# Loads reordered at the start and at a stage turn, sums ahead of low parts, and another last product in a fused mixing, attention and feed-forward kernel

**Profile.** The page is one execution under the profiler, slowest core; times in us unless marked ns, Lnnn a source line. Parts: engine busy times, 40 slices in busy tenths (PEclk is TensorE's granted clock), DMA queues, the critical chain, the costliest instruction groups (busy, mean ns, idle before and its releaser), DMA issues.

```text
span 1143.8 us, 21448 instructions
## 1 busy us (share of the span) xinstructions
PE 1126.4 (98%) x8619; PEld 948.0 (83%) x8619; DVE 926.5 (81%) x1741; ACT 357.8 (31%) x662; POOL 54.1 (5%) x24
## 2 busy tenths in 40 slices
PE   6999999999999999999999999999999999999998
PEld 5888888888888888888888888788888888888887
DVE  5989878879879789798798799888767777867775
ACT  4334333333332342433433334323222211122210
POOL 0000000000000000000000000110000022221112
PEclk9999999999999999999999999999999999999999
DMA  8414205115125024034033177875549923333312
GB/s 253 150 56 150 83 28 167 66 41 160 60 65 161 34 92 158 11 111 139 21 111 130 45 274 266 332 226 171 183 131 337 353 86 104 97 116 115 98 37 93
DMA packets 99812, 151.81 MB, mean 133 GB/s; under 512 B 7426, under 2 KB 84354, under 8 KB 97026
## 3 DMA queue, kind: packets, MB, share of 16 engines
q1 hardware_dynamic: 98706, 135.76, 36.6%
q10 hardware_dynamic: 1008, 14.68, 3.1%
HBM read 95.88 MB, written 54.54 MB: 132 GB/s over the span
## 4 chain that ended last, share of the span: by engine, by line
PE 95%; DMA 2%; DVE 1%; SPq 1%; issue 0%; ACT 0%; DVEq 0%; ACTq 0%
PE psum L921 46%; PE psum L996 25%; PE psum L1014 5%; PE psum L904 3%; PE psum L873 2%; PE psum L889 2%; PE psum L1048 2%; PE psum L1030 2%; DMA f_raw<-y_scratch 2%; PE psum L262 2%; PE psum L933 2%; PE psum L882 1%; PE psum L1032 1%; PE psum L945 1%; PE psum L898 1%; DMA m_x<-in_x 0%
## 5 line engine op out<-in xcount | busy, mean ns | idle before, releaser
L921 PE MATMUL psum<-z,w_hi 128*128 128x512 f32 x1536 | 481.6, 395 | 0.0
L921 PEld LDWEIGHTS psum<-z,w_hi 128*128 128x128 f32 x1536 | 282.5, 188 | 55.7 <-issue 0.4
L921 PE MATMUL psum<-z,w_lo 128*128 128x512 f32 x768 | 300.3, 391 | 0.0
L996 PE MATMUL psum<-f_wform,f_act_hi 128*128 128x512 f32 (+1 forms) x912 | 280.9, 390 | 2.1 <-DVE f_act_lo L1436 2.1
L996 PEld LDWEIGHTS psum<-f_wform,f_act_hi 128*128 128x128 f32 x912 | 168.9, 189 | 35.7 <-DVE f_act_lo L1436 2.5
L996 PE MATMUL psum<-f_wform,f_act_lo 128*128 128x512 f32 (+1 forms) x456 | 176.6, 387 | 0.0
L921 PEld LDWEIGHTS psum<-z,w_lo 128*128 128x128 f32 x768 | 144.0, 188 | 31.8
L996 PEld LDWEIGHTS psum<-f_wform,f_act_lo 128*128 128x128 f32 x456 | 86.0, 189 | 17.8
L848 POOL TENSOR_TENSOR f_xn<-f_x,_bbase 128x1024 f32<-128x1024 f32 x16 | 50.6, 3161 | 1011.8 <-DVE f_x L1486 681.3
L1183 ACT ACTIVATE f_act_hi<-f_act_sum 128x512 fp32r<-128x512 f32 x64 | 40.4, 632 | 119.4 <-DVE f_act_sum L1430 45.3
L1183 ACT ACTIVATE f_act_hi<-f_raw 128x512 fp32r<-128x512 f32 x56 | 33.6, 626 | 105.5 <-DVE f_raw L1518 65.1
(11 more groups left out here) (170 smaller groups left out, 1481.4 us busy)
## 6 DMA issues: line engine op xcount, KB each, us to landing
w_forms<-f_prep_lo SPq DMA_DIRECT2D x16, 896.0 KB, 5.3
f_wform<-w_forms SPq DMA_DIRECT2D x7, 2048.0 KB, 13.3
f_wform<-w_forms ACTq DMA_DIRECT2D x7, 2048.0 KB, 17.0
w_st<-in_wqkvT SPq DMA_DIRECT2D x7, 1536.0 KB, 6.4
w_forms<-f_prep_hi SPq DMA_DIRECT2D x16, 640.0 KB, 6.4
m_x<-in_x SPq DMA_DIRECT2D x16, 512.0 KB, 4.0
y_scratch<-a_ysb SPq DMA_DIRECT2D x32, 256.0 KB, 2.9
f_raw<-y_scratch SPq DMA_DIRECT2D x8, 1024.0 KB, 6.1
```

Source lines behind the costliest of these rows:

```text
L921: mm = pe.matmul(dst, w[:, c, x, :], zs, start=(c == 0 and i == 0), stop=(c == KC - 1 and i == 2))
L996: mm = pe.matmul((prod_bank[i], bank[0])[part][:, cols], a[:, c, :], wform[i][:, w, c, cols], start=(i < 4 and c == 0 and n == 0), stop=(c ...
```

**Starting point.**

| what | value |
| --- | --- |
| measured time, median of 3 | 1147.35 us (1146.01 to 1151.09) |
| the profiled execution's own time | 1145.63 us |
| its span in the profile | 1143.8 us |
| TensorE busy | 1126.4 us, 98% of the span |
| VectorE busy | 926.5 us, 81% |
| ScalarE busy | 357.8 us, 31% |
| GpSimd busy | 54.1 us, 5% |
| load of y for group 1 | issued at 715.03 us, landed 20.24 us later |
| loads of forms 4, 5 and 6 (2 MB each) | issued from 712.59 us on; landed after 8.8, 13.3 and 18.6 us |

**Task.**

```python
h   = gelu(gelu(cond @ W0 + b0) @ W1 + b1)
att = softmax(h @ W2 + b2)                                   # 32 x 8
z   = einsum('boi,bih->boh', einsum('bk,koi->boi', att, weight), x) + att @ bias_k
q, k, v = split(z @ w_attn.T)                                # 32 heads of 32, rope on q and k
y   = softmax(causal(q @ k.T / sqrt(32))) @ v                # per batch, 64 positions
y  += gate * softmax(q @ ak.T / sqrt(1024)) @ av             # ak, av: 10 adapter rows through w_attn
x1  = x + y @ w_proj.T
c   = grouped_conv1d(x1, taps=9, groups=4) + cond @ c_weight.T + fside
base   = c @ W_base.T + b_base                               # 1024 -> 1024
h, rw  = c @ A (8 experts, rank 16), softmax of the two highest router logits
out = x1 + base + 2 * sum over the two experts of rw * h @ B
```

**Modification.** Five places are edited. At the start x of pair 4 is loaded ahead of the three broadcasts of the bias, x of pair 5 ahead of Q's weights and x of pair 6 right behind them, all ahead of the ten constants; the load of x into a buffer waits until the pair before it in that buffer is mixed. VectorE's wait for the constants moves to the first rotation that reads them. The low part of pair 14 moves from ahead of the adapter sums to behind them. At the turn to the groups y of group 1 is loaded ahead of form 6, and VectorE and ScalarE make the parts of group 1 ahead of the first output blocks and of the last copy of y. In the last group product 4 (into bank A, halved) is made last instead of product 6 (into bank B), row 2 is finished before it, and three quarter-size or half-size stores of the first row stand at the end.

```diff
@@ -216,8 +216,12 @@
                 Sync.load_x(sp, i)
             sp.wait_ge(aggb_out, 16)
             for u in range(1, NU):
+                if u == 1:
+                    Sync.load_x(sp, NX)
                 sp.dma_start(aggb[u][:], aggb_dram[:, u * UT:(u + 1) * UT].broadcast_to([P, UT])).then_inc(aggb_in[u], 16)
+            Sync.load_x(sp, NX + 1)
             Sync.load_w(sp, Q_)
+            Sync.load_x(sp, NX + 2)
 
     class Tensor:
 
@@ -640,12 +644,11 @@
         @block.sync
         def _(sp):
             mix_sync.begin(sp)
-            mix_sync.load_x(sp, 4)
             for dst, src in ((wte[:, 0:KC * NA], "wteT"), (cosT[:], "cos"), (sinT[:], "sin"), (mask[:], "mask"), (ident[:], "ident"),
                              (gate[:], "gate"), (asel[:], "asel"), (amask[:], "amask"), (afold[:], "afold"), (alow[:], "alow")):
                 sp.dma_start(dst, d[src]).then_inc(consts, 16)
             mix_sync.load_w(sp, V_)
-            for i in range(5, NP):
+            for i in range(UP + 3, NP):
                 mix_sync.load_x(sp, i)
             sp.wait_ge(z_mm, NP)
             for dst, src in ((iota, "iota"), (bbase, "bbase"), (toep, "toep")):
@@ -738,8 +741,10 @@
                     early(u)
                 if n == NG * NU - 1:
                     sp.wait_ge(mm_done[V_], NU * NG)
-                    for i in range(4, NPROD):
-                        load_form(i)
+                    load_form(4)
+                    load_form(5)
+                    load_y(1)
+                    load_form(6)
                 if not first(g, u):
                     store_y(*((g, u - 1) if u else (g - 1, NU - 1)))
 
@@ -778,7 +783,8 @@
                 if G >= 1:
                     put_aside(G - 1, 0)
                     put_aside(G - 1, 1)
-                load_y(G + 1)
+                if G >= 1:
+                    load_y(G + 1)
                 load_x(G + 1, 1)
                 if G == 0:
                     store_y(NG - 1, NU - 1)
@@ -808,21 +814,26 @@
                 if G < 2 * NJ - 2:
                     spread(2 * (G - NJ + 2))
                     spread(2 * (G - NJ + 2) + 1)
-                store_out(G, 0)
+                if G < 2 * NJ - 1:
+                    store_out(G, 0)
 
             for G in range(NJ - 1):
                 proj_group(G)
             turn_group()
             for G in range(NJ, 2 * NJ):
                 ffn_group(G)
-            for part in range(2):
-                cols = slice(HALF // 2 * part, HALF // 2 * (part + 1))
-                sp.wait_ge(row2_set, 2 * NJ + part)
-                sp.dma_start(out[NB - 2:NB].rearrange("b c (s n) -> (b c) s n", s=2)[:, :, cols],
-                             x1[:, 1, :].rearrange("p (s n) -> p s n", s=2)[:, :, cols]).then_inc(stored[1], 16)
+            def store_columns(done, cols):
+                sp.wait_ge(row1_set, 2 * (2 * NJ - 1) + done)
+                sp.dma_start(out[NB - 4:NB - 2, :, cols].rearrange("b c l -> (b c) l"), x1[:, 0, cols]
+                             ).then_inc(stored[0], 16)
+
+            store_columns(1, slice(HALF, L))
+            store_out(2 * NJ - 1, 1)
+            store_columns(2, slice(0, HALF // 2))
+            store_columns(3, slice(HALF // 2, HALF))
             sp.wait_ge(y_out, 16 * NG * NU)
-            sp.wait_ge(stored[0], 16 * NJ)
-            sp.wait_ge(stored[1], 16 * (NJ + 1))
+            sp.wait_ge(stored[0], 16 * (NJ + 2))
+            sp.wait_ge(stored[1], 16 * NJ)
 
         @block.gpsimd
         def _(pool):
@@ -988,7 +999,10 @@
                     pe.wait_ge(u22_set, G + 1)
                 if i == 6:
                     pe.wait_ge(w12_set, G + 1)
-                parts = 2 if G == 2 * NJ - 1 and prod_bank[i] is bB else 1
+                halved = G == 2 * NJ - 1 and prod_bank[i] is bA
+                if halved and i == 0:
+                    pe.wait_ge(conv_set, 2 * NP)
+                parts = 2 if halved else 1
                 for part in range(parts):
                     cols = slice(HALF // parts * part, HALF // parts * (part + 1))
                     for c in range(KH):
@@ -996,7 +1010,7 @@
                             mm = pe.matmul((prod_bank[i], bank[0])[part][:, cols], a[:, c, :], wform[i][:, w, c, cols],
                                            start=(i < 4 and c == 0 and n == 0), stop=(c == KH - 1 and n == 2),
                                            skip_group_check=True)
-                    if part == parts - 1 or i == NPROD - 1:
+                    if part == parts - 1 or i == 4:
                         mm.then_inc(prod, 1)
 
             def convolve(p):
@@ -1041,7 +1055,7 @@
                 tr.then_inc(hw_tr, 1)
 
             def low_rank(G, dst, t, part):
-                dsts = (dst[:, 0:HALF // 2], bank[0][:, HALF // 2:HALF]) if G == 2 * NJ - 1 and dst is bB else (dst[:],)
+                dsts = (dst[:, 0:HALF // 2], bank[0][:, HALF // 2:HALF]) if G == 2 * NJ - 1 and dst is bA else (dst[:],)
                 for n, to in enumerate(dsts):
                     cols = slice(HALF // len(dsts) * n, HALF // len(dsts) * (n + 1))
                     for h, w in split_passes(hwThi, hwTlo, loraBhi, loraBlo):
@@ -1097,7 +1111,8 @@
                     turn_hidden(G)
                 if NJ <= G < 2 * NJ - 1:
                     convolve(2 * (G - NJ + 1))
-                product(G, 4)
+                if G < 2 * NJ - 1:
+                    product(G, 4)
                 if NJ <= G < 2 * NJ - 1:
                     convolve(2 * (G - NJ + 1) + 1)
                 product(G, 5)
@@ -1105,12 +1120,16 @@
                     if G == NJ:
                         pe.wait_ge(lora_lo, 1)
                     pe.wait_ge(hwT_set, G - NJ + 1)
+                    if G == 2 * NJ - 1:
+                        pe.wait_ge(s1_set, G + 1)
                     low_rank(G, bA, 0, 0)
                     low_rank(G, bC, 0, 1)
                     low_rank(G, bD, 1, 2)
                     pe.wait_ge(w12_set, G + 1)
                     low_rank(G, bB, 1, 1)
                 product(G, 6)
+                if G == 2 * NJ - 1:
+                    product(G, 4)
 
             for G in range(1, 2 * NJ):
                 group(G)
@@ -1185,10 +1204,14 @@
             def first_share(G):
                 act.wait_ge(prod, NPROD * G + 1)
                 wait(act, v2_set, G)
+                if G == 2 * NJ - 1:
+                    act.activation(s1[:, 0:HALF // 2], bA[:, 0:HALF // 2], ACT.Copy)
+                    act.activation(s1[:, HALF // 2:HALF], bank[0][:, HALF // 2:HALF], ACT.Copy).then_inc(s1_set, 1)
+                    return
                 act.activation(s1[:], bA[:], ACT.Copy).then_inc(s1_set, 1)
 
-            def next_forms(G):
-                for f in form_order(G)[:-1]:
+            def next_forms(G, done=0):
+                for f in form_order(G)[done:-1]:
                     high(G, f)
                     if G == NJ and f == A12:
                         load_form(4)
@@ -1263,8 +1286,10 @@
             high(0, S3)
             first_share(0)
             attend_copies(m)
+            high(1, A11)
+            high(1, A22)
             y_copy(m)
-            next_forms(1)
+            next_forms(1, 2)
 
             def group(G):
                 j = G - NJ
@@ -1303,8 +1328,6 @@
                 mix_vector.low(dve, i - 1)
             mix_vector.low(dve, UP - 1)
             mix_vector.add(dve, UP)
-
-            dve.wait_ge(consts, 16 * NCONST)
 
             def mix_on(i0, i1):
 
@@ -1465,11 +1488,6 @@
             def share12(G):
                 dve.wait_ge(prod, NPROD * G + 4)
                 dve.wait_ge(v2_set, G + 1)
-                if G == 2 * NJ - 1:
-                    h = HALF // 2
-                    dve.tensor_tensor(w12[:, 0:h], bB[:, 0:h], w12[:, 0:h], ALU.add)
-                    dve.tensor_tensor(w12[:, h:HALF], bank[0][:, h:HALF], w12[:, h:HALF], ALU.add).then_inc(w12_set, 1)
-                    return
                 dve.tensor_tensor(w12[:], bB[:], w12[:], ALU.add).then_inc(w12_set, 1)
 
             def out_half(G, t, half, src, other):
@@ -1503,7 +1521,7 @@
                 out_half(G, 0, 1, bC, w12[:]).then_inc(row1_set, 1)
 
             def row2(G):
-                dve.wait_ge(prod, NPROD * G + 7)
+                dve.wait_ge(prod, NPROD * G + (6 if G == 2 * NJ - 1 else 7))
                 dve.wait_ge(u21_set, G + 1)
                 out_half(G, 1, 0, bB, u2[:, 0, :])
                 out_half(G, 1, 1, bB, u2[:, 1, :]).then_inc(row2_set, 1)
@@ -1589,6 +1607,8 @@
                     dve.wait_ge(cleared, NCLEAR - 1)
                 if not first(g, u):
                     attend_softmax(n - 1)
+                if n == 0:
+                    dve.wait_ge(consts, 16 * NCONST)
                 rotate(K_, bK, kr, n, ((scores, 2 * n),), n)
                 if n == 0:
                     mix_on(NP - 5, NP - 1)
@@ -1596,7 +1616,7 @@
                     prep_sums(prep_at(n))
```

(20 more changed lines are left out.)

**Effect.** About level: a run takes 0.39% less time than it did.

The kernel after took 1144.72 us in median (1141.6 to 1146.68, 18 runs), the kernel before in the same comparison 1149.68 us (1145.69 to 1151.2, 18 runs). The ratio is 0.9961 with a 95% interval of 0.9951 to 0.9971: faster by 4.5 us (3.3 to 5.6 us); the two medians lie 5.0 us apart. The profiled execution of after took 1144.89 us, its span is 1143.1 us; TensorE is busy for 1130.4 us of it (99%), VectorE for 928.2 us, ScalarE for 358.1 us, GpSimd for 54.4 us.

A forecast was written before the change was run, and what follows sets the result against it. TensorE, busy for 98% of the span, was taken to set the end. Gains of 4.3 us (start), 3.3 us (turn) and 0.4 us (end) sum to 8.0 us, less 1 us for late loads: 1140.4 us, range 1137.5 to 1144.5.

The forecast's parts named there:

- the late load of y: Turn to group 1: y landed at 735.27 us; ahead of form 6 it lands near 730 us, removing TensorE's 2.1 us wait.
- The start: Start of the kernel: earlier x loads give 3.2 us, adapter sums about 1.1 us; 4.3 us in sum.
- two waits for x: Start: TensorE's waits for x, 4.1 us in sum, both go; first projection limited by pair 3's low part, ending at 25.73 us.
- The step that x of pair 5 would be there as well: Start: with x of pairs 4 and 5 ahead of Q's weights and the constants, both waits for x go.
- The turn: Turn to group 1: wait and slow clock go, 0.5 us lost to form 6; net gain 3.3 us.
- the collision of VectorE's low parts with GpSimd's add: Turn to group 1: two low parts taking 3.97 us stop colliding with GpSimd's add, which now comes later.
- 1.7 us of slow clock: Turn to group 1: clock at 0.50 behind the wait, 0.83 and 0.81 beside it; some 1.7 us over three stretches.
- Form 6 last: Turn to group 1: form 6 lands last, near 735 us, but its product wants it at 734.6 us; 0.5 us lost.
- The rival of the forecast: Form 6 and x of pair 7 land 3 to 4 us late, slow clock behind each; all gain lost, 1150 us.
- the 1 us that the forecast took off for late loads: Whole kernel: 1 us taken off the gain for x or weights that land late while the queue is full.
- The adapter sums: Start, further on: sums no longer stand behind one low part, which takes about 1.1 of the 1.4 us wait.
- The end: End: same TensorE work; last add some 0.3 us shorter, last store halved, second row stored just ahead; gain 0.4 us.

**Why the prediction was wrong in its size and its time.**

**What the change brought, and from where.** The kernel became faster by 4.5 us (ratio 0.9961, 0.9951 to 0.9971), where 7 us were forecast. The largest part of the missing gain is the turn, the step from the last unit of attention to the groups of block products: an instruction of VectorE that GpSimd's add held up, and not the late load of y, had caused the wait that was to go, and the new order met the same adds again, so that it gained 1.6 us by the traces instead of 3.3 us. The larger part of the gain seems to come from the start: with the start of the change alone the kernel took 1146.05 us against 1148.80 us (ratio 0.9972, 0.9959 to 0.9985), 3.2 us by the ratio (1.7 to 4.7 us). The turn alone gave 1.4 us by the ratio (1148.03 us, ratio 0.9988, 0.9973 to 1.0003), an interval that takes in no gain at all and overlaps with that of the start. The end was not run by itself; the traces put it at 0.3 to 0.6 us.

**The start: 4.3 us forecast, 3.2 us measured, and by another way.** The forecast took two waits for x of 4.1 us from one profile of before, let both go, and let the first projection begin at 25.73 us, where the low part of pair 3 is done. It never began so early: with the new order it began at 27.77, 29.57 and 31.98 us in three traces. The wait for pair 4 went (2.00 us to 0.17 us). The step that x of pair 5 would be there as well failed: TensorE waited 1.90 us and 2.90 us for it in two of the three, with the granted clock at 0.50 behind it. In the new order the sync engine stands in front of the load of pair 4 until the first pair is mixed, and the bias broadcasts, x of pair 5 and Q's weights come behind it in one bunch. Where the clock had risen as early as in the forecast's own profile, x of pair 5 was issued 4.3 us earlier than before but took 7.3 us to land instead of 5.1 us, so that its mixing began 2.2 us earlier (25.01 against 27.18 us); with the slow clock behind it and a wait of 1.17 us for x of pair 7, only 0.3 to 0.6 us were left up to the first scores (66.45 us against 66.77 and 67.00 us). Where the clock rises later, each mixing ends later, each load of x waits for one, and the old order pays more: 3.61 us of waiting for pair 5, then 3.75 us for 16 instructions that take 2.02 us at the full clock, first scores at 71.64 us. The new order had them at 67.58 and 69.80 us with a late clock.

By these traces the new start gives 1.8 to 4.1 us where the clock rises late and 0.3 to 0.6 us where it rises early, as it had in the profile that the forecast was made from. That it found nearly the measured amount there was luck. That the 3.2 us arise in this way is not shown, as no run set the moment of the rise, and the times do not quite fit it: the fastest of 18 executions took 1141.60 us with the change and 1145.69 us without, 4.1 us apart, where the traces account for some 2 us at an early clock (an estimate: 0.3 to 0.6 us at the start and as much at the end, 1.6 us at the turn, less 0.4 us between the first scores and the groups).

**The turn: 3.3 us forecast, 1.6 us measured.** The forecast took the late landing of y for the cause of the 2.1 us wait, and said that the collision of VectorE's low parts with GpSimd's add would go as well, since the add comes later. That step failed. With GpSimd's two bias adds that run in group 1 replaced by clearing the same tile, which reads nothing, the stretch from the first product of the groups to the first convolution took 99.39 us with y loaded late and 99.33 us with y loaded early: without the collision the place of the load makes no difference. With it, it takes 102.19 us and 100.60 us. So the collision was the cause of the wait, and y had come in time: it landed at 735.27 us, and with 0.64 us for ScalarE's high part and 0.68 us for a low part TensorE would have had its operand at about 736.7 us, before it was done with group 0 at 737.3 us. The change moved the first of the two collisions to other low parts (4.24 us for two in the changed kernel), where it costs 0.23 us. The second, with GpSimd's second add, is there in both orders (2.8 us for one low part): behind it TensorE waited 0.87 us in the changed kernel, and 0.76 us with the start of the change alone, where the turn is the old one and the clock did not fall; in the profile of before, where the clock fell, TensorE came later and did not have to wait. The 2.8 us between 102.19 and 99.39 us were there to be had, and not the 3.8 us of wait and slow clock that the forecast added up: its 1.7 us of slow clock hold time in which TensorE was waiting in any case, and without the collisions TensorE meets another wait of 0.55 us. The change got 1.6 us of them. The fall of the clock does not come every time: in one trace of the old turn it stayed away, and the stretch took 101.50 us; the new turn took 100.05 to 100.66 us in four traces.

The Trainium skill (SBUF — State Buffer, SBUF: two separate sides) says that VectorE with two inputs in SBUF and GpSimd with an instruction that reads SBUF share a port pair that one of them holds for its whole instruction. The traces agree: a low part takes 0.68 us alone, 3.37 us when it meets GpSimd's add of 2.97 us, and two take 1.29 us beside GpSimd's clearing.

**Form 6 last: 0.5 us forecast, 0.3 us measured.** In the changed kernel TensorE's weight load waited 0.3 us for a form. The rival of the forecast, form 6 and x of pair 7 landing 3 to 4 us late with a slow clock behind each, came in part: TensorE waited for x of pair 7 in three of the five traces of the new start, for 1.10, 1.17 and (with small extra products ahead of the mixing) 2.12 us, and the granted clock stayed at 1.00 behind it. This is about the 1 us that the forecast took off for late loads.

**The adapter sums: right in the place.** The wait before the scores fell from 1.40 to 0.26 us, 1.1 us as forecast. But 0.4 us came back at once: TensorE waits 0.35 us for ScalarE's copy of v right behind the scores, and the stretch from the scores to the first product of the groups is 648.70 us instead of 648.31 us.

**The end: 0.4 us forecast, 0.3 to 0.6 us measured, of two parts.** The tail behind the last product fell from 3.68 to 2.74 us, but the stretch before it grew from 322.85 to 323.48 us (323.2 to 323.3 us in three other traces with the new end): with product 4 last, product 5 comes right behind the turn of the hidden part and waits 0.40 us for VectorE's `f_u` (0.2 us in two of the others). The forecast had TensorE doing the same work with nothing lost, and a tail 0.4 us shorter; that the net came out right is luck in part.

**The time.** The forecast subtracted 7 us from 1147.35 us, the median of three runs of before. Over 18 runs before had 1149.68 us, 2.3 us more. The changed kernel's median, 1144.72 us, lies 4.3 us above the forecast of 1140.4 us and 0.2 us above the range: 2.3 us of this are the level of before, and 2.0 us the gain, which is 5.0 us between the medians (4.5 us by the ratio) instead of 7 us.

**What stays open.** Why TensorE's clock rises at about 12.6 us in one execution and near 21 us in another, and how often each comes. 31 small products on ones of 8 rows, 14 us of TensorE's time ahead of the mixing, did not bring it up: they ran at the half pace throughout, and the kernel before took 1160.04 us with them. With the load of pair 4 put behind the bias broadcasts, the kernel took 1143.69 us (ratio to before 0.9953, 0.9937 to 0.9969), not told apart from the change as it is; its trace had the scores 1.0 us earlier. The end part has no run of its own.

**What to carry to other kernels.**

When a load lands late and an instruction beside it is five times as long as its kind, take the two apart before moving the load: here the long instruction, not the load, held TensorE. Moving work out from under a collision with GpSimd is worth what the next work that it meets can bear, so follow the add to its new place. Where loads wait for products, read several executions of the start: one profile shows one moment of the clock's rise, and others may pay other waits. A load that must wait for a product holds back every load behind it on the same queue, so count what it holds before moving it to the front.

**What the runs showed of the hardware.**

- TensorE ran at the half pace at the start (0.23 us for an instruction of 128 columns) while the profile printed a granted clock of 1.00; it changed to 0.11 us by about 12.6 us in three executions and between about 17.5 and 21 us in four.
- 31 small products of 8 rows, 14 us of TensorE's time, left it at the half pace, and the mixing behind them ran its first products at it too.
- Waits of TensorE of 1.90, 2.13, 2.90 and 3.61 us were each followed by a granted clock of 0.50; others of 1.9, 2.13 and 2.36 us by none.
- A 128x512 subtraction on VectorE, 0.68 us alone, took 3.37 us beside GpSimd's 128x1024 add, and two of them 1.29 us beside GpSimd's clearing of the same tile.
- Loads of x, 512 KB each, took 3.2 to 7.3 us from issue to landing; the 7.3 us were those of pair 5, issued right behind the bias broadcasts and ahead of Q's weights.
